# Small ScalarE work placed between the relus, a tile in slot 2, and counts moved into slot 3, in an adaLN block with mixture of experts

**Profile.** The page is one execution under the profiler, slowest core; times in us unless marked ns, Lnnn a source line. Parts: engine busy times, 40 slices in busy tenths (PEclk is TensorE's granted clock), DMA queues, the critical chain, the costliest instruction groups (busy, mean ns, idle before and its releaser), DMA issues.

```text
span 268.5 us, 4883 instructions
## 1 busy us (share of the span) xinstructions
PE 227.8 (85%) x1500; PEld 189.2 (70%) x1500; DVE 157.1 (59%) x666; ACT 132.2 (49%) x349; POOL 131.8 (49%) x150
## 2 busy tenths in 40 slices
PE   6777989698898788989896999868598897999971
PEld 5353886577776667878885789767497896876751
DVE  2682878688649868463996571567234324153566
ACT  2222263344574565566565566517625576554530
POOL 7100114838605627476572077728770577247740
PEclk9987999999999999998999799799959999999998
DMA  6779961339502249993325999304399954313122
GB/s 183 283 248 324 363 202 63 116 99 286 189 0 90 92 133 314 315 317 105 103 81 165 300 333 319 94 20 168 108 320 347 341 164 126 110 49 90 49 79 78
DMA packets 52985, 48.10 MB, mean 179 GB/s; under 512 B 4552, under 2 KB 48352, under 8 KB 52960
## 3 DMA queue, kind: packets, MB, share of 16 engines
q1 hardware_dynamic: 44560, 37.86, 43.5%
q0 software_dynamic: 3584, 7.35, 9.5%
q10 hardware_dynamic: 4816, 2.58, 3.4%
HBM read 16.74 MB, written 14.43 MB: 116 GB/s over the span
## 4 chain that ended last, share of the span: by engine, by line
PE 49%; DVE 13%; issue 12%; ACT 10%; POOL 9%; DMA 4%; SPq 1%; POOLq 1%; ACTq 0%; DVEq 0%
PE hidden L989 12%; PE y L989 11%; PE bank_b L989 7%; PE bank_e L989 4%; POOL yg L460 4%; ACT xn L518 3%; POOL h_slots L448 3%; ACT h2T L496 3%; PE bank_c L989 2%; PE bank_c L1109 2%; PE bank_a L989 2%; DVE part L848 2%; PE bank_d L989 2%; PE bank_d L1051 2%; ACT relu L561 2%
## 5 line engine op out<-in xcount | busy, mean ns | idle before, releaser
L448 POOL DMA_INDIRECT h_slots<-h,slot x56 | 57.1, 1019 | 57.5 <-issue 57.1
L561 ACT ACTIVATE relu<-hidden,wst 128x128 f32<-128x128 f32 x168 | 52.3, 369 | 38.0 <-PE hidden L989 37.9
L460 POOL DMA_INDIRECT yg<-y_slots,slot x56 | 54.3, 970 | 33.4 <-DMA y_slots<-yq 17.2
L989 PE MATMUL y<-wall,relu 128*128 (+1 forms) x408 | 64.5, 291 | 4.4 <-ACT relu L561 2.8
L989 PEld LDWEIGHTS y<-wall,relu 128*128 128x128 f32 x408 | 54.9, 198 | 14.8 <-issue 7.0
L989 PE MATMUL hidden<-xgT,wst 128*128 128x128 f32 x336 | 55.2, 292 | 2.0 <-issue 1.3
L989 PEld LDWEIGHTS hidden<-xgT,wst 128*128 128x128 f32 x336 | 47.9, 207 | 2.9 <-issue 1.8
L830 DVE TENSOR_TENSOR yq<-y,wst 128x512 f32<-128x512 f32 (+1 forms) x19 | 12.5, 658 | 29.4 <-PE y L989 23.2
L435 POOL TENSOR_TENSOR rstd<-var_eps,half_power 128x4 f32<-128x4 f32 x8 | 8.3, 1039 | 26.6 <-DVE var_eps L635 26.5
L568 ACT ACTIVATE relu<-hidden,column_data 128x512 f32<-128x512 f32 x16 | 11.0, 687 | 12.3 <-PE hidden L989 12.3
L518 ACT ACTIVATE xn<-x_all,shift,rstd 128x128 f32<-128x128 f32 x32 | 13.1, 484 | 7.3 <-DVE shift L703 6.0
(11 more groups left out here) (157 smaller groups left out, 384.8 us busy)
## 6 DMA issues: line engine op xcount, KB each, us to landing
wst<-wall SPq DMA_DIRECT2D x84, 193.0 KB
xg<-h_slots SPq DMA_DIRECT2D x18, 256.0 KB, 3.7
y_slots<-yq SPq DMA_DIRECT2D x18, 256.0 KB, 3.8
h_slots<-zeros SPq DMA_DIRECT2D x2, 1536.0 KB, 10.5
x_all<-x_dram SPq DMA_DIRECT2D x8, 256.0 KB, 7.5
rows<-gate_rows SPq DMA_DIRECT2D x8, 256.0 KB, 7.6
out_dram<-x_all ACTq DMA_DIRECT2D x7, 256.0 KB, 2.5
wall<-w1t_dram SPq DMA_DIRECT2D x1, 1024.0 KB, 6.8
```

Of the source, the lines that this page charges most:

```text
L448: nc.gpsimd.indirect_dma_start(h_slots[c % 2], bass.IndirectOffsetOnAxis(ap=slot[:, g, j, k:k + 1], axis=0), h2[:, g % 4, j, :], None).the ...
L460: nc.gpsimd.indirect_dma_start(yg[:, g % 2, j, k, :], None, y_slots[c], bass.IndirectOffsetOnAxis(ap=slot[:, g, j, k:k + 1], axis=0)).then ...
L561: last = nc.scalar.activation(relu[:, u % 2, hb, 0:P], ps[:, hb * P:(hb + 1) * P], ACT.Relu, bias=staged[:, hb:hb + 1])
L989: return nc.tensor.matmul(dst, lhsT, rhs, start=start, stop=stop)
```

**Old kernel.**

| | before |
|---|---|
| time, median of 3 runs | 268.45 us (268.31 to 270.79) |
| the profiled execution's own time | 270.74 us |
| span in its profile | 268.5 us |
| mean granted clock of TensorE | 0.952 |
| busy: PE / PEld | 227.8 us (85%) / 189.2 us (70%) |
| busy: DVE / ACT / POOL | 157.1 (59%) / 132.2 (49%) / 131.8 us (49%) |
| the chain that ended last, by engine | PE 49%, DVE 13%, issue 12%, ACT 10%, POOL 9%, DMA 4% |

**Computes.**

```python
# x: (16, 256, 128), float32; c: (16, 128)
mod = (silu(c) @ wmod).reshape(16, 6, 1, 128)
sa, ca, ga, sb, cb, gb = (mod[:, i] for i in range(6))
ga = (2 * (ga >= 0) - 1) * maximum(abs(ga), 0.25)        # gb alike
h = layernorm(x) * (1 + ca) + sa
q, k = relu(h @ Wq.T + bq), relu(h @ Wk.T + bk)
v, A = h @ Wv.T + bv, sigmoid(h @ Wa.T + ba)
wk = k * exp(cumsum(log(A + 1e-6), axis=1, reverse=True))
scores = tril(einsum("btd,bsd->bts", q, wk))
x = x + ga * (scores @ v) / (scores.sum(-1, keepdims=True) + 1e-6)
h = layernorm(x) * (1 + cb) + sb
xt = h.reshape(4096, 128)                                 # 8 experts, hidden width 256
w, idx = top_k(xt @ Wg.T + bg, 2); w = softmax(w, axis=1)
y_e = relu(xt @ W1[e].T + b1[e]) @ W2[e].T + b2[e]        # for every expert e
out = x + gb * (the two chosen experts' y_e of each token, weighted by w)
```

**Patch.** One tile of every period moves from slot 1 to slot 2 in PLAN. On ScalarE, the normalisation of x2 (xn) goes tile by tile between the relus of slot 1 where the period's slot 0 has tiles, and h2, h1 and the shares go between the relus of slot 3 (`beside`). The weighings behind a routed unit are one per unit over four units, VectorE's finish follows the fourth, and the stores come later. VectorE's shift stands ahead of v, its finish of groups 0 and 1 goes from slot 1 to slot 2, and slots_of and experts_of ahead of the units of slot 3. TensorE's counts go behind the second unit of slot 3; those of group 6 use bank_a, and the values of group 7 no longer wait for its slots.

```diff
@@ -77,7 +77,7 @@
 
 
 
-PLAN = ((0, 0, 0, 0), (0, 0, 0, 0), (0, 4, 0, 4), (0, 4, 0, 3), (4, 4, 0, 4), (4, 4, 0, 3), (4, 4, 0, 4), (4, 4, 0, 3))
+PLAN = ((0, 0, 0, 0), (0, 0, 0, 0), (0, 3, 1, 4), (0, 3, 1, 3), (4, 3, 1, 4), (4, 3, 1, 3), (4, 3, 1, 4), (4, 3, 1, 3))
 WARM = (10, 10, 8, 16)
 SLOT_COUNT = len(WARM)
 
@@ -87,9 +87,17 @@
 FINALS = {(5, 0): 0, (7, 0): 1}
 FINALS_BEHIND = {62: 2, 76: 3, 85: 4, 89: 5, 91: 6}
 
+STORED_BEHIND = {69: 2, 83: 3, 86: 4, 90: 5}
+
 LEARNT = {1: 0, 3: 1, 5: 2, 7: 3}
 
+COUNTS_BEHIND = 1
+
 BIAS_T, BIAS_MM = 64, 67
+
+
+def unit_is_tile(u):
+    return UNITS[u].expert is None
 
 
 def units_of(period, slot):
@@ -490,15 +498,15 @@
             nc.scalar.activation(c_sig[:], c_in, ACT.Sigmoid).then_inc(c_sig_done, 1)
             nc.scalar.copy(wall[:, :, B1_AT:W2_AT], b1.rearrange("p (e h) -> p e h", e=E)).then_inc(b1_placed, 1)
 
-            def modulate(g, dst, ps, shift_at, done):
-                for b, cols in enumerate(SEQUENCES):
-                    at = g * BG + b
+            def modulate(g, dst, ps, shift_at, done, sequences=range(BG)):
+                for b in sequences:
+                    cols, at = SEQUENCES[b], g * BG + b
                     nc.scalar.activation(dst[:, cols], ps[:, cols], ACT.Identity, scale=mod[:, shift_at + 1, at:at + 1],
                                          bias=mod[:, shift_at, at:at + 1]).then_inc(done, 1)
 
-            def h1_of(g):
+            def h1_of(g, sequences=range(BG)):
                 act.wait_ge(xn1_T, g + 1)
-                modulate(g, h1, bank_a, 0, h1_act)
+                modulate(g, h1, bank_a, 0, h1_act, sequences)
 
             def a_of(g):
                 act.wait_ge(a_mm, g + 1)
@@ -512,9 +520,9 @@
                 act.wait_ge(q_mm, g + 1)
                 nc.scalar.activation(qT[:], bank_a[:], ACT.Relu, bias=bqka[:, 0:1]).then_inc(q_done, 1)
 
-            def normalise_x2(g):
+            def normalise_x2(g, tiles):
                 act.wait_ge(shift_done, g + 1)
-                for j in range(J):
+                for j in tiles:
                     nc.scalar.activation(xn[:, j, :], x_all[:, g * J + j, :], ACT.Identity, scale=rstd[:, j:j + 1],
                                          bias=shift[:, j:j + 1]).then_inc(xn2, 1)
 
@@ -534,11 +542,11 @@
                 nc.scalar.activation(share[:, g, 0, :], gap[:], ACT.Sigmoid).then_inc(shares_done, 1)
                 nc.scalar.activation(share[:, g, 1, :], gap[:], ACT.Sigmoid, scale=-1.0).then_inc(shares_done, 1)
 
-            def weigh_first(g):
+            def weigh_first(g, tiles=range(J)):
                 act.wait_ge(gathered[g % 2], 16 * (gathers_before(g) + J * K))
                 if finals_order.index(g):
                     act.wait_ge(part2_done, J * finals_order.index(g))
-                for j in range(J):
+                for j in tiles:
                     nc.scalar.activation(part1[:, j, :], yg[:, g % 2, j, 0, :], ACT.Copy,
                                          scale=share[:, g, 0, j:j + 1]).then_inc(part1_done, 1)
 
@@ -573,20 +581,39 @@
                     if UNITS[u].tile == 0:
                         take_rows(UNITS[u].quad)
 
+            def beside(period, slot_no, i):
+
+                if period == G:
+                    return
+                if slot_no == 1 and i < J and units_of(period, 0):
+                    normalise_x2(period, range(i, i + 1))
+                if slot_no == 3 and i == 0 and period != DENSE:
+                    h2_of(period)
+                if slot_no == 3 and i < BG and period + 2 < G:
+                    h1_of(period + 2, range(i, i + 1))
+                if slot_no == 3 and i == BG:
+                    shares_of(period)
+
             def ffn(period, slot_no):
-                for u in units_of(period, slot_no):
+                for i, u in enumerate(units_of(period, slot_no)):
                     if not (UNITS[u].tile == 0 and period < G and slot_no == 0):
                         for q in prefetched(u):
                             take_rows(q)
                     relu_of(u)
-                    if u - 1 in FINALS_BEHIND:
-                        store_final(FINALS_BEHIND[u - 1])
-                    if u in FINALS_BEHIND:
-                        weigh_first(FINALS_BEHIND[u])
+                    beside(period, slot_no, i)
+                    if u in STORED_BEHIND:
+                        store_final(STORED_BEHIND[u])
+                    for first, g in FINALS_BEHIND.items():
+                        if unit_is_tile(first) and first <= u < first + J:
+                            weigh_first(g, range(u - first, u - first + 1))
+                        elif u == first:
+                            weigh_first(g)
                 if (period, slot_no) in FINALS:
                     weigh_first(FINALS[period, slot_no])
-                if (period, slot_no - 1) in FINALS:
-                    store_final(FINALS[period, slot_no - 1])
+                if (period, slot_no - 3) in FINALS:
+                    store_final(FINALS[period, slot_no - 3])
+                for i in range(len(units_of(period, slot_no)), J):
+                    beside(period, slot_no, i)
 
             act.wait_ge(mod_ready, 2)
             h1_of(0)
@@ -606,14 +633,10 @@
                 if p + 1 < G:
                     q_of(p + 1)
                 ffn(p, 1)
-                normalise_x2(p)
+                if not units_of(p, 0):
+                    normalise_x2(p, range(J))
                 h2T_of(p)
                 ffn(p, 2)
-                if p != DENSE:
-                    h2_of(p)
-                if p + 2 < G:
-                    h1_of(p + 2)
-                shares_of(p)
                 ffn(p, 3)
             ffn(G, 0)
             store_final(FINALS_BEHIND[len(UNITS) - 1])
@@ -741,8 +764,9 @@
                 c, half = CHUNK_OF[g], g % 2
                 second, n = g != CHUNKS[c][0], J * (CHUNKS[c].index(g) + 1)
                 dve.wait_ge(count_mm, g + 1)
-                total = bank_e[:, E * J:E * J + E]
-                ranks = bank_e[:, 0:E * J].rearrange("p (e j) -> p e j", e=E)
+                bank_n = bank_a if g == DENSE - 1 else bank_e
+                total = bank_n[:, E * J:E * J + E]
+                ranks = bank_n[:, 0:E * J].rearrange("p (e j) -> p e j", e=E)
                 nc.vector.tensor_tensor(over[:, :, 0:n], total.unsqueeze(2).to_broadcast([P, E, n]),
                                         full_tiles[:, 0:n].unsqueeze(1).to_broadcast([P, E, n]), ALU.is_gt).then_inc(tiles_step, 1)
                 dve.wait_ge(tiles_step, TILE_STEPS[g] + 1)
@@ -890,8 +914,9 @@
                         take_combT()
                     if u == BIAS_MM + 1:
                         start_sums()
-                    if u in FINALS_BEHIND:
-                        finish(FINALS_BEHIND[u])
+                    for first, g in FINALS_BEHIND.items():
+                        if u == first + (J - 1 if unit_is_tile(first) else 0):
+                            finish(g)
 
             def finish_in(period, slot_no):
                 if (period, slot_no) in FINALS:
@@ -957,28 +982,28 @@
                 ffn(p, 0)
                 measure_x2(p)
                 flush()
+                shift_of(p)
                 if p + 1 < G:
                     v_of(p + 1)
-                shift_of(p)
                 if p + 2 < G:
                     measure_in(p + 2)
-                finish_in(p, 0)
                 ffn(p, 1)
                 flush()
                 if p + 1 < G:
                     mask_scores(p + 1)
                 if p + 2 < G:
                     normalise_in(p + 2)
+                finish_in(p, 0)
                 ffn(p, 2)
                 flush()
                 route(p)
-                ffn(p, 3)
                 if p == DENSE:
                     combine_weights()
                 else:
                     slots_of(p)
                     if p == CHUNKS[CHUNK_OF[p]][-1]:
                         experts_of(CHUNK_OF[p])
+                ffn(p, 3)
             ffn(G, 0)
             flush()
 
@@ -1037,7 +1062,7 @@
                 pe.wait_ge(v_done, BG * (g + 1))
                 if g:
                     pe.wait_ge(h2_done, g)
-                    pe.wait_ge(slot_done, g)
+                    pe.wait_ge(slot_done, g if g < DENSE else g - 1)
                 for b, ps in enumerate((bank_d, bank_e)):
                     pe.wait_ge(s_masked, BG * g + b + 1)
                     mm(ps[:, 0:D + 1], scores[:, b, 0:P], v[:, b * JB, 0:D + 1])
@@ -1066,10 +1091,13 @@
 
             def counts_of(g):
                 half = g % 2
+                bank_n = bank_a if g == DENSE - 1 else bank_e
                 pe.wait_ge(so_far_done, g + 1)
-                mm(bank_e[:, 0:E * J], ones_bf[:], so_far[:, half, :, 0:J], stop=False)
-                mm(bank_e[:, 0:E * J], earlier[:], member[:, half, :, 1:], start=False)
```

(12 more changed lines are left out.)

**Predicted.** TensorE was taken to set the pace from period 2 on; filled waits and an earlier scatter summed to about 12 us, of which 9 were counted as waits partly return, giving 258.5 us, range 252.5 to 264.5.

**After the run.** Run time went down by 3.5%.

The changed kernel takes 260.44 us (median of 4 runs, 258.36 to 266.22) against 268.39 us for the kernel before: a ratio of 0.9653, 95% interval 0.9578 to 0.9728. The profiled execution took 259.64 us.

What follows compares the result with a forecast made beforehand.

Steps and rivals of the forecast that it cites:

- Waits for the slots, 0.70 and 2.14 us: TensorE's values wait for the previous group's slot arithmetic; with counts_of and slots_of earlier these waits should go, 2.8 us.
- An earlier scatter in period 3: The scatter in period 3 comes earlier and may bring chunk 1 forward by 1 to 2 us.
- The tile in slot 2: In periods 2 to 7 a tile's four matmuls fill some 0.45 us of TensorE's 1.11 us h2T wait: about 2.7 us.
- this return: The tile's output and VectorE's take_y, ahead of route in slot 2, put about 1 us more before the counts.
- xn between the relus, with the later finish and stores: Normalised rows came late in periods 5 and 7, 1.43 and 1.62 us; moving store_final and finish later should gain 3 us.
- Four weighings in a row: Four weighings in a row held up a relu by 1.62 us; spread over four units they should gain 1.6 us.
- The clock may give back 1 us: Granted clock is 0.93 in period 6; slow stretches follow the h2T wait, so filling it may give back 1 us.
- The tail keeps its length: The last sixteen gathers start when the last routed outputs are stored, so whatever TensorE gains before reaches the end.
- The way to slower: xn waits for shift behind four scatters; TensorE starves some 1 us in six periods, counts wait on route: 273 us; slower 0.06.
- taken off in a lump for waits that return: Of about 12 us over all terms only 9 were counted, because filled waits partly return as later ones.

**Why the prediction was right, and where it was wrong.**

The forecast was 258.5 us, 252.5 to 264.5, faster; measured were 260.44 us against 268.39. The main cause of the gain is that TensorE no longer waits for VectorE's slot arithmetic, because the counts run inside slot 3 and not at the period's end. With the counts alone put back the kernel took 264.93 and 265.31 us, a ratio of 0.9836 (0.9724 to 0.9948) against 0.9653 (0.9578 to 0.9728) with the whole change, so some 5 us, about half of the gain, hang on them (the two intervals just touch); in the profiles, from period 2 to the last logits, 3.6 us of it are idle time of TensorE, 15.69 us against 12.08. With the counts alone moved on the kernel before, the stretch from period 2 to the last logits took 131.41 us instead of 135.05 at a lower clock, and its period 6 took 22.13 us, exactly as with the whole change, at the same granted clock of 1.00.

- **Waits for the slots, 0.70 and 2.14 us, will go.** Right; a third one, 0.71 us ahead of period 3, went too. VectorE had stood idle 3.93 us for the counts in period 4; now 0.33 us. The slots are done 7.59 us after the period's logits began instead of 10.05 us, so GpSimd's scatter starts earlier too. The new wait of the counts for so_far (0.27 to 0.72 us in four periods) gives part back.
- **An earlier scatter in period 3 brings chunk 1 forward by 1 to 2 us.** Right in kind, but the loaded rows then became the limit. TensorE gets the rows that it waits for in period 4 22.18 us after period 3 began instead of 23.06, and now waits 1.49 us for them instead of 1.06. Periods 3 and 4 together took 44.16 us instead of 46.85; with counts and finish alone 44.14 us, though period 3 ran there at a clock of 0.92 (20.22 us instead of 18.74). So in these profiles what TensorE gained in period 3 it lost in period 4.
- **The tile in slot 2 fills 0.45 us of the wait for h2T in six periods, 2.7 us.** The wait did shrink, from 1.11 to 0.67 us, but in period 6 no time came of it: 22.13 us with the tile in slot 2, 22.06 with the tile back in slot 1 and all else as changed. The tile's output now stands ahead of VectorE's route, so there the logits' addition starts 1.15 us later (2.25 instead of 1.10 us after the logits began) and the counts wait for it. The forecast named this return. What it did not name is period 5, where VectorE's later finish also stands in slot 2: without a tile there the counts waited 1.55 us, and the period took 26.59 us instead of 24.61 at nearly the same clock. In the total neither shows: with the tile back the ratio was 0.9674 against 0.9653, inside both intervals.
- **xn between the relus, with the later finish and stores, brings 3 us.** The waits for xn in periods 5 and 7 fell from 1.43 and 1.62 to 0.19 and 1.12 us, 1.7 us in all. What mainly did it is the later finish and store. ScalarE had been held in period 5 by the store that waits for VectorE's finish, as its timeline before shows:

```profile
141.19 0.41 ACTq L547 DMA_DIRECT2D out_dram<-x_all  x1
141.64 1.65 ACT L518 ACTIVATE xn<-x_all,shift,rstd 128x128 f32<-128x128 f32 x4 [1.36 <-DVE x_all L855]
```

With xn, h2, h1, the shares and the shift put back the kernel took 260.43 us, ratio 0.9584, and waited 0.26 and 1.13 us for xn, so the order between the relus brought nothing there. With the finish, the weighings and the stores put back the waits were 0.81 and 1.56 us; with only the counts moved on the kernel before they were 1.44 and 1.62 us.
- **Four weighings in a row hold up a relu by 1.62 us; spread, they cost nothing.** This step failed, in its reading of the row. ScalarE's timeline before shows what stood there: the store waits for VectorE's finish, and the copy behind it starts 1.77 us late:

```profile
226.37 0.38 ACTq L547 DMA_DIRECT2D out_dram<-x_all  x1
226.79 0.48 ACT L552 COPY xgT<-bank_c 128x384 f32<-128x384 f32 x1 [1.77 <-DVE x_all L855]
```

After the change the first weighing waits for its gather, and the relu behind it with it:

```profile
213.93 0.40 ACT L550 ACTIVATE part<-yg,share 128x128 f32<-128x128 f32 x1 [2.56 <-DMA yg<-y_slots,slot]
214.24 0.61 ACT L569 ACTIVATE relu<-hidden,wst 128x128 f32<-128x128 f32 x2
```

TensorE waits 1.99 us there. The weighing of a group stood at a fixed unit; with TensorE further ahead, the gather's data were not there yet. With counts and finish alone moved, TensorE came to this unit later, at a clock of 0.86 in chunk 3; the first weighing then waited 0.30 us and started at 213.44 us, so it is the gather and not TensorE that sets this time. Chunk 3 gained 0.79 us, at a higher clock, and its idle time grew by 1.75 us. From 161 to 214 us the chain that ended last no longer runs through TensorE but through GpSimd's scatters, the loads that SyncE issues, the outputs' stores and GpSimd's gathers. That this is why the tile and the new order bring nothing in the total fits these rows; no run tested it.
- **The clock may give back 1 us, since a filled h2T wait ends the slow stretches.** The reason failed: with the tile back in slot 1 the wait was 1.11 us again, and periods 4 and 6 ran at 1.00 all the same. In the profiled pair the clock gave more than 1 us: TensorE's busy time fell by 2.46 us from period 2 to the last logits and by 2.54 us in chunk 3. It is not the cause of the gain. The kernel with counts and finish alone spanned 256.2 us at a mean clock of 0.957, the one before 268.5 us at 0.952.
- **The tail keeps its length.** Nearly: from the first of the last sixteen gathers to the end 30.1 us against 30.5. But that gather waited 4.45 us for the last output's store (VectorE done at 223.31, gather at 227.76 us) where it had waited 2.92 us, so not all that TensorE gained reached the end.
- **The way to slower, xn stalled by the shift behind GpSimd's scatters in every period.** It did not come: TensorE's longest wait for xn is 1.12 us, against 1.62 before.

So the mechanism was right in its main step, the waits for the slots: for them and the earlier chunk the forecast had 3.8 to 4.8 us, and about 5 hang on the counts. That the total came near is in part luck. About 3 us were taken off in a lump for waits that return, and other terms are what did not come: the 1.6 us of the weighings, some 1.3 us of those for xn, and the tile's 2.7 us, of which the total shows nothing. Still open is the share of the finish in the total, since two runs with it put back are too few, and whether the tile and the new order are worth anything in the total: without both the ratio was 0.9749 (0.9652 to 0.9845), with them, on the same chip, 0.9651 (0.9536 to 0.9766).

**What to carry to other kernels.**

When several engines hand a small chain of work round (counts, slots, scatter), look at how long the engine in the middle stands idle for a tiny instruction of the busy engine: VectorE's 3.93 us before the first use of the counts showed where to move them. A wait that is filled is a gain only if what fills it does not stand ahead of the next link of the chain; check who runs next on the other engine. Work that is moved late, as the finish was, needs something in that place to cover it: without the tile in slot 2 TensorE waited 1.55 us in period 5. A step that waits for a DMA, put at a fixed place in an engine's order, can become a wait when the engine in front of it gets faster.

**What the runs showed of the hardware.**

The granted clock differed widely between executions of one program: the changed kernel had means from 0.945 to 0.981, the kernel before from 0.927 to 0.959. A stretch that the change does not touch shows it: the transposes of group 1's input start at 22.09 us in the profile before and at 20.56 us in the one after, and the first 25.00 us ran at a clock of 0.92, the first 23.50 us after at 0.99; these 1.53 us of the 10.6 us between the two spans are no gain of the change. The two profiles of the changed kernel differ in the same way: its first values start at 25.49 us with a clock of 0.95 up to there, and at 27.06 us with 0.88. The Trainium skill's page "TensorE: Matmul & The Clock Gate", section "What's actually happening", says that how many matmuls run at the lower of the two levels, 1.2 and 2.4 GHz, at a kernel's start varies from run to run; these two profiles of one kernel agree, 1.57 us apart.
